# Four stages of a transformer megakernel: table warm-ups, merged key and query read-backs, moved slots and sends

**Trace summary.** One profiled execution on the slowest core, in us unless ns is written; L12 is line 12 of the kernel. 1 busy time (PEld: TensorE's weight loads), 2 busy tenths in 40 slices (PEclk: granted clock), 3 DMA queues, 4 the chain that ended last, 5 costly groups with the idle time before them and its releaser, 6 DMA issues. The chain is left out here.

```text
span 1267.4 us, 24602 instructions
## 1 busy us (share of the span) xinstructions
PE 1089.4 (86%) x6892; PEld 806.0 (64%) x6892; DVE 854.0 (67%) x2732; ACT 670.4 (53%) x1875; POOL 615.3 (49%) x750
## 2 busy tenths in 40 slices
PE   4588999999835999967899999999999826899978
PEld 2344555555325999953577777777777625799965
DVE  4565788887344766635768778787776535777758
ACT  2155777776612444424667677776877712344421
POOL 3123457667753000033565676777654744566630
PEclk8688999999967999978999999999999957999989
DMA  3367774453337565521100133131300133655544
GB/s 115 89 198 210 234 212 119 134 164 103 120 124 233 167 176 170 173 67 34 30 28 8 51 114 97 59 105 51 104 22 22 43 120 112 188 158 153 144 172 175
DMA packets 118580, 151.99 MB, mean 120 GB/s; under 512 B 13506, under 2 KB 103358, under 8 KB 117296
## 3 DMA queue, kind: packets, MB, share of 16 engines
q1 hardware_dynamic: 77360, 86.67, 23.0%
q0 software_dynamic: 14944, 37.64, 9.0%
q10 hardware_dynamic: 26144, 26.12, 6.5%
HBM read 78.35 MB, written 76.07 MB: 122 GB/s over the span
## 5 line engine op out<-in xcount | busy, mean ns | idle before, releaser
L1813 PE MATMUL f_experts_ps_g<-f_experts_rows_t,f_experts_stage 128*128 128x128 f32 x1536 | 207.7, 279 | 1.0 <-DVE f_experts_act_t L1883 0.5
L1813 PEld LDWEIGHTS f_experts_ps_g<-f_experts_rows_t,f_experts_stage 128*128 128x128 f32 x1536 | 191.1, 195 | 2.1 <-issue 0.9
L1377 POOL TENSOR_SCALAR g_w<-g_w,b_share 128x256 f32<-128x256 f32 x128 | 133.1, 1040 | 105.9 <-DVE b_share L1652 103.9
L1517 ACT ACTIVATE g_w<-b_ps_s,b_peak 128x256 f32<-128x256 f32 x256 | 119.4, 472 | 105.0 <-DVE b_peak L1659 104.1
L1108 DVE TENSOR_REDUCE a_row_max<-a_ps_m 128x2 bf16<-128x512 f32 (+1 forms) x192 | 129.5, 683 | 49.5 <-PE a_ps_m L880 48.5
L1009 ACT ACTIVATE a_probs<-a_ps_s 128x512 f32<-128x512 f32 x192 | 113.7, 603 | 80.4 <-PE a_ps_s L848 80.0
L1370 POOL DMA_INDIRECT b_got<-results,g_slot_out x64 | 69.4, 1085 | 170.4 <-POOLq L139 157.6
L815 POOL TENSOR_SCALAR_AFFINE_SELECT a_probs<-a_probs 128x512 f32<-128x512 f32 x128 | 85.9, 678 | 105.7 <-ACT a_probs L1009 104.9
L1416 PE MATMUL b_ps_s<-b_k_t,b_weights_q_t 128*128 128x256 f32 x512 | 134.2, 384 | 0.0
L1858 POOL DMA_INDIRECT chosen<-f_experts_res,f_experts_target x96 | 97.7, 1018 | 71.5 <-issue 48.6
L1839 ACT COPY f_experts_rows_t<-f_experts_ps_t 128x256 f32<-128x256 f32 x192 | 71.5, 372 | 113.6 <-PE f_experts_ps_t L1804 113.3
(11 more groups left out here) (317 smaller groups left out, 2444.6 us busy)
## 6 DMA issues: line engine op xcount, KB each, us to landing
slots_in<-a_zeros ACTq DMA_DIRECT2D x16, 1040.0 KB, 6.0
f_experts_rows<-slots_in SPq DMA_DIRECT2D x96, 130.0 KB, 2.3
f_experts_rows<-slots_in SPq DMA_DIRECT2D x96, 128.0 KB, 2.3
results<-f_experts_res SPq DMA_DIRECT2D x96, 128.0 KB, 2.2
g_w<-a_scratch SPq DMA_DIRECT2D x48, 192.0 KB
g_w<-in_w ACTq DMA_DIRECT2D x4, 2048.0 KB, 9.7
chosen<-b_zeros SPq DMA_DIRECT2D x8, 1024.0 KB
store_got<-chosen SPq DMA_DIRECT2D x8, 1024.0 KB, 10.6
```

The source lines that it names most:

```text
L1377: nc.gpsimd.tensor_scalar(probs[:, n % PROBS, 0], probs[:, n % PROBS, 0], share[:, n % SMALL, 0:1], None, ALU.mult).then_inc(p_scaled, 1)
L1517: last = nc.scalar.activation(probs[:, n % PROBS, c], ps_s[:, n % 2, c * T:(c + 1) * T], ACT.Exp, bias=peak[:, n % SMALL, c:c + 1], accum_ ...
L1813: last = nc.tensor.matmul(ps_g[:, j % 2, half * P:(half + 1) * P], stage[:, j % STAGES, k, half * INNER:(half + 1) * INNER], rows_t[:, j % ...
```

**Old kernel.**

- time, median of 3 runs: 1271.98 us (1269.98 to 1273.62)
- the profiled execution's own time: 1269.22 us
- its span in the profile: 1267.4 us
- TensorE busy: 1089.4 us (86%)
- VectorE busy: 854.0 us (67%)
- ScalarE busy: 670.4 us (53%)
- GpSimd busy: 615.3 us (49%)
- mean granted TensorE clock: 0.932

**Computes.**

```python
x = x + attn_a(layernorm(x))   # 32 heads of 8, 8 key heads, rotary, causal softmax
x = x + ffn(layernorm(x))      # rms norm, 32 experts, top 4, capacity, plus a shared expert
x = x + attn_b(layernorm(x))   # 16 heads of 128, low-rank queries and keys, softmax without a mask
x = x + ffn(layernorm(x))
# attn_a: scores = where(causal, -inf, q @ k.T) / sqrt(8); softmax(scores) @ v; @ Wo
# ffn:    x routed to its top 4 experts (rows beyond an expert's capacity dropped):
#         eo = (silu(buf @ w13[:, :I]) * (buf @ w13[:, I:])) @ w2; weighted sum per token
```

**Patch.**

- The first activation functions of A, B and the expert blocks are called once on a one-column tile `warm` at the start of ScalarE's program in each block, and A's first wait of ScalarE is moved to where the zeros are first used.
- On GpSimd in A, the fill of the spare key rows stands behind the first batch's root in place of ahead of it.
- Slot T1 of batch 0 goes from unit 12 to unit 8 of step -1, which puts it ahead of X (the turn of batch 1's normalised rows) and of batch 1's first projection.
- Keys are read back in 3 transfers of 24 partitions in place of 9 of 8, each half of the queries in 1 of 72 partitions in place of 3 of 24, with a source that repeats. The maxima of batch 0's first half are loaded ahead of batch 1's store and read-back.
- In A's router on VectorE `slots`, which releases the sends, stands ahead of `add_shared`, which adds the shared expert's output to x.
- In step 8 of B (the step of the last batch's roots) the sends of batch 6 stand at units 5 (one), 9 (one) and 12 (six) in place of one at each of units 5 to 12; the roots stand at units 8 and 11.
- In the expert blocks TensorE loads the expert numbers of 8 blocks before the turn of the first of them in place of after it.

```diff
--- before.py
+++ after.py
@@ -658,16 +658,20 @@
     MOVES = {2: (1, 1), 6: (0, 0), 14: (0, 1), 18: (1, 0)}
     FIRST, LAST = -3, B + 4
 
-    order = [(t, name) for t in range(FIRST, LAST) for v, name in SLOTS_OF.items() if 0 <= t - BEHIND[name] < B]
+    def slots_of(t):
+
+        return {**{v: name for v, name in SLOTS_OF.items() if name != "T1"}, 8: "T1"} if t == -1 else SLOTS_OF
+
+    order = [(t, name) for t in range(FIRST, LAST) for v, name in sorted(slots_of(t).items()) if 0 <= t - BEHIND[name] < B]
     bank_of = {(name, t - BEHIND[name]): n % 2 for n, (t, name) in enumerate(order)}
     taken = {(name, t - BEHIND[name]): n // 2 for n, (t, name) in enumerate(order)}
 
     def work_at(t, v):
 
-        if v not in SLOTS_OF:
+        if v not in slots_of(t):
             return None, None
-        b = t - BEHIND[SLOTS_OF[v]]
-        return (SLOTS_OF[v], b) if 0 <= b < B else (None, None)
+        b = t - BEHIND[slots_of(t)[v]]
+        return (slots_of(t)[v], b) if 0 <= b < B else (None, None)
 
     def slot_before(t, v):
         return (t, v - 1) if v else (t - 1, UNITS - 1)
@@ -692,6 +696,7 @@
         stats, mv, xn = m.sb("stats", [P, 2, 6]), m.sb("mv", [P, 2, 2]), m.sb("xn", [P, 2, D])
         minus_mean, veps, rstd, shift = (m.sb(n, [P, 2]) for n in ("minus_mean", "veps", "rstd", "shift"))
         w_qkv, w_o, zeros = m.sb("w_qkv", [P, KD, WQKV]), m.sb("w_o", [P, KD, D]), m.sb("zeros", [P, DW])
+        warm = m.sb("warm", [P, 1])
         ident_b, future_b = m.sb("ident_b", [P, P], BF16), m.sb("future_b", [P, P], BF16)
         x_t, ctx_n, ctx_t = m.sb("x_t", [P, KD, 2, P]), m.sb("ctx_n", [P, 2, HA, DA]), m.sb("ctx_t", [P, KD, 2, P])
         rotated, rest = m.sb("rotated", [P, DA, NQK]), m.sb("rest", [P, DA, NQK])
@@ -745,14 +750,13 @@
 
             def load_queries(b, half):
                 heads = slice(half * HA // 2, (half + 1) * HA // 2)
-                for n in range(SPLIT):
-                    sp.dma_start(q_t[n * 24:n * 24 + 24, b % 2, heads], rows(b)[:, heads]).then_inc(q_loaded[half][b % 2], 16)
+                every = rows(b)[:, heads].rearrange("(n r) h t -> n r h t", n=1).broadcast_to([SPLIT, SPLIT * DA, HA // 2, T])
+                sp.dma_start(q_t[0:KROWS, b % 2, heads], every).then_inc(q_loaded[half][b % 2], 16)
 
             def load_keys(b):
                 for n in range(SPLIT):
-                    for i in range(SPLIT):
-                        at = n * 24 + i * DA
-                        sp.dma_start(k_t[at:at + DA, b % K_RING], rows(b)[n * DA:n * DA + DA, HA:NQK]).then_inc(k_loaded[b % K_RING], 16)
+                    part = rows(b)[n * DA:n * DA + DA, HA:NQK].rearrange("(i r) h t -> i r h t", i=1).broadcast_to([SPLIT, DA, GA, T])
+                    sp.dma_start(k_t[n * SPLIT * DA:(n + 1) * SPLIT * DA, b % K_RING], part).then_inc(k_loaded[b % K_RING], 16)
 
             def load_maxima(b, half):
                 heads = slice(half * HA // 2, (half + 1) * HA // 2)
@@ -765,17 +769,19 @@
                     load_queries(t, 1)
                 if t >= 1:
                     load_maxima(t - 1, 1)
+                if t == 0:
+                    load_maxima(t, 0)
                 if t + 1 < B:
                     read(sp, ("T0", t + 1))
                     read(sp, ("T1", t + 1))
                     if t >= 1:
-                        sp.wait_ge(q_loaded[1][(t + 1) % 2], 16 * SPLIT * ((t - 1) // 2 + 1))
+                        sp.wait_ge(q_loaded[1][(t + 1) % 2], 16 * ((t - 1) // 2 + 1))
                     sp.dma_start(scratch[(t + 1) % 2].rearrange("(i p) t -> p i t", p=P), parts_t[:]).then_inc(stored, 16)
                     sp.wait_ge(stored, 16 * (t + 2))
                     load_keys(t + 1)
                     wait(sp, s_ready, (t - 1) * UNITS + HALF)
                     load_queries(t + 1, 0)
-                if 0 <= t < B:
+                if 0 < t < B:
                     load_maxima(t, 0)
             sp.wait_ge(w_o_loaded, 16)
             sp.wait_ge(s_ready, B * UNITS)
@@ -785,10 +791,6 @@
 
         @block.gpsimd
         def _(pool):
-            nc.gpsimd.memset(k_t[64:KROWS + 1].rearrange("p s g t -> p (s g t)"), -1.0).then_inc(keys_made, 1)
-
-            pool.wait_ge(keys_made, 1)
-
             def root(b):
 
                 pool.wait_ge(stats_ready, b * 2 + 2)
@@ -820,6 +822,10 @@
                         low(t + 2, 0)
                     if v == 20 and 0 <= t + 3 < B:
                         root(t + 3)
+                        if t == FIRST:
+                            pool.wait_ge(root_ready, 1)
+                            nc.gpsimd.memset(k_t[64:KROWS + 1].rearrange("p s g t -> p (s g t)"), -1.0).then_inc(keys_made, 1)
+                            pool.wait_ge(keys_made, 1)
                     if v == 16 and 0 <= t - 2 < B:
                         router.layer_root(pool, t - 2)
                     if v == 22 and 0 <= t - 2 < B:
@@ -866,9 +872,9 @@
 
 
                 if n == 0:
-                    pe.wait_ge(k_loaded[b % K_RING], 16 * SPLIT * SPLIT * (b // K_RING + 1))
+                    pe.wait_ge(k_loaded[b % K_RING], 16 * SPLIT * (b // K_RING + 1))
                 if n in (0, HALF):
-                    pe.wait_ge(q_loaded[n // HALF][b % 2], 16 * SPLIT * (b // 2 + 1))
+                    pe.wait_ge(q_loaded[n // HALF][b % 2], 16 * (b // 2 + 1))
                 group, c = n // 3, min(n % 3, 1)
                 reps = REP // (c + 1)
                 first = group * REP + (n % 3 == 2) * reps
@@ -961,6 +967,8 @@
                     e = (t - 4) * 8
                     nc.scalar.dma_start(g.w13[:, e:e + 8], dram["w13"][e:e + 8].rearrange("e (k p) f -> p e k f", p=P)).then_inc(g.w13_loaded, 16)
                 n = (t - 1) * 6 + v // 4
+                if n == 0 and v % 4 == 3:
+                    act.wait_ge(zeros_made, 1)
                 if 1 <= t <= 3 and v % 4 == 3 and n < CLEARS:
                     clear_slots(act, g, zeros, n)
 
@@ -1038,7 +1046,8 @@
                             router.firsts(act, t - 3)
                     bulk(t, v)
 
-            act.wait_ge(zeros_made, 1)
+            act.wait_ge(globals_made, 1)
+            nc.scalar.activation(warm[:], g.minus_half[:], ACT.Exp)
             for t in range(FIRST, LAST):
                 step(t)
             act.wait_ge(g.w13_loaded, 16 * 4)
@@ -1169,9 +1178,9 @@
                             read(dve, ("P", t - 3))
                             router.locate(dve, t - 3)
                         if v == 19:
+                            router.slots(dve, t - 3)
+                        if v == 21:
                             router.add_shared(dve, t - 3, ps_w[:, bank_of["D", t - 3]], left[bank_of["D", t - 3]])
-                        if v == 21:
-                            router.slots(dve, t - 3)
 
             for t in range(FIRST, LAST):
                 step(t)
@@ -1303,6 +1312,12 @@
         n = (t * HB + v - 7) // QUAD
         return (n, 0 if v % QUAD == 3 else 1) if 0 <= n < B * GROUPS else None
 
+    def sends_at(t, v):
+
+        if t == B:
+            return {5: (0,), 9: (1,), 12: range(2, 2 * TOPK)}.get(v, ())
+        return (v - 5,) if 5 <= v < 5 + 2 * TOPK else ()
+
     with ExitStack() as ctx:
         m = Memory(nc, ctx, "b")
         norm_buffers(m)
@@ -1398,8 +1414,9 @@
                         router.layer_root(pool, t - 1)
                     if v == 11 and 0 <= t - 1 < B:
                         router.rms_root(pool, t - 1)
-                    if 5 <= v < 5 + 2 * TOPK and 0 <= t - 2 < B:
-                        router.send(pool, t - 2, v - 5)
+                    if 0 <= t - 2 < B:
+                        for n in sends_at(t, v):
+                            router.send(pool, t - 2, n)
 
             for t in range(FIRST, LAST):
                 step(t)
@@ -1823,9 +1842,9 @@
 
             for t in range(BLOCKS + 2):
                 if t < BLOCKS:
-                    turn(t)
                     if t % RING == 0:
                         owners[t // RING] = table_lap(pe, g.owner, registers, t // RING, E - 1)
+                    turn(t)
                 if 0 <= t - 1 < BLOCKS:
                     gate_up(t - 1)
                 if t >= 2:
@@ -1843,6 +1862,7 @@
                 wait(act_e, act_ready, j - DEEP + 1)
                 nc.scalar.activation(silu[:, j % DEEP], ps_g[:, j % 2, 0:P], ACT.Silu).then_inc(silu_ready, 1)
 
+            nc.scalar.activation(warm[:], g.minus_half[:], ACT.Silu)
             for t in range(BLOCKS + 1):
                 if t < BLOCKS:
                     move_rows(t)
```

**After the run.** The edit cost 2.8% of the run time.

The changed kernel takes 1308.69 us (median of 4 runs, 1305.67 to 1310.97) against 1272.8 us for the kernel before beside it: a ratio of 1.028, 95% interval 1.0254 to 1.0310. It is slower by 36 us. The profiled execution has a span of 1306.8 us against 1267.4 (+39.4 us).

A forecast was written before the change was run, and what follows sets the result against it. TensorE was taken to bound the middle of the stages, with gains at the seams: 7.5 (head) + 1.5 (maxima) + 2 (end of A) + 3.5 (end of B) + 3 (experts) + 0.5 (exponential) = 18 us, so 1254 us, range 1244 to 1265.

The forecast's parts named there:

- the time for the queries to land: Head of A: TensorE waits 10.68 us for the queries; the same bytes must still arrive, so 2 us of gain counted.
- The rival: A's read-backs: repeated source on fewer DMA engines, keys and queries later, 3 us per batch, about 1278 us; slower 0.04.
- The key issues: Head of A: issuing keys falls from 3.02 us for 9 transfers to about 1 for 3.
- The ends of A and B: A: first send about 2 us sooner, slots ahead of add_shared; B: fewer sends ahead of the roots, about 3.5 us.
- The expert blocks: Expert blocks: a table load of 1.28 us hidden twice and part of a register load, 3 us together.
- B's first exponential: Block B, first exponential: a gain of at most 1 us, entered in the sum as 0.5.
- The head of A: Start of A: sooner first rows, store, key and query issues, about 7.5 us; maxima loaded earlier, 1.5 more.

**Why the prediction was wrong.**

The forecast was 1254 us, 18 us faster; measured were 1308.7 us, 36 us slower.

**The main cause.** Keys and queries are read back from DRAM in three copies over the partitions, and the change merged these reads into fewer transfers. Their source then has the three copies as its outermost dimension, and they are carried by 3 of the 16 DMA engines: while they run alone, the share of busy DMA engines stands at 0.19 (3 of 16) at 75 to 79 GB/s. In attention A TensorE's waits for the queries, and for the row of score maxima that is loaded behind these reads, rise by 33.4 us. From the first maxima to the last scores the mean granted clock falls with these waits from 0.95 to 0.88, and the same 1820 matmuls take 11.6 us longer. Together that is 45.0 of the 45.7 us that A lost. With only the read-backs put back as they were the kernel took 1266.2 us; with the merged read-backs alone, put into the kernel before, 1316.2 us; with merged transfers of the same number and size but the 24 (or 8) rows outermost, 1254.3 us. The Trainium skill (DMA: Bandwidth & Descriptors, "Why a DMA increments its semaphore by 16 and not by 1") says that a transfer runs on the largest number of engines up to 16 that divides the slowest dimension of both sides, and its "Rules for kernel authors" name a leading broadcast of c copies as one that is held to at most c engines. The trace agrees, with its share of 0.19 and 1032 packets under 512 B fewer.

**The step that failed: the time for the queries to land.** The prediction reasoned that the same bytes must still arrive, and counted 2 us of gain from fewer issues. The bytes were the same, the engines that carried them were not. From the first key issue to the first maxima it took 15.7 us where it had taken 10.7, so the 5 us by which the store and the key issues moved ahead were all lost: the first maxima start at 42.8 us in both traces. Fewer issues gained nothing there either: with all else changed, the same stretch took 8.7 us with the read-backs of before (27.40 to 36.06) and 8.6 us with the merged ones and the rows outermost (28.32 to 36.94).

**The rival was named and priced too low.** The prediction's strongest way to a slower kernel was this one: a repeated source on fewer engines, so that keys and queries land later in every batch, at 3 us for each of 8, with 4% for slower. That fewer engines carry them was right; the price was about half of what it cost. Between first maxima and last scores the changed kernel lost 45.7 us, 5.7 for each of 8 batches. And most of it was another wait than the one named: those for the queries, which stood at batch 0 alone before the change, grew by 7.9 us in all, those for the 8 KB row of maxima by 25.5 us, since the row stands behind the reads and lands 11.3 to 14.6 us after its issue in the six steps in which TensorE waits for it.

**The key issues.** Forecast: from 3.02 us for 9 transfers to about 1 for 3. Measured: 2.37 us, 0.8 each: a merged key transfer cost more than twice as much to issue as one of the old ones (3.02 / 9, 0.34 us), so the step gave 0.65 us in place of 2.

**The ends of A and B.** Forecast 2 and 3.5 us; measured 2.2 and 3.9 us between the last scores of the stage and the start of the next. These two steps held, and they repeat: in the four traces with these moves the stretch is 1.9 to 2.4 us shorter at the end of A and 3.6 to 3.9 us at the end of B than in the kernel before. The row of GpSimd's timeline that starts the rms root shows the second; first before (last scores of B at 1007.8 us), then after (1050.8):

```profile
1028.55 0.22 POOL L346 TENSOR_SCALAR b_r_meps<-b_r_ssq 128x2 f32<-128x2 f32 x1
```

```profile
1067.82 0.22 POOL L346 TENSOR_SCALAR b_r_meps<-b_r_ssq 128x2 f32<-128x2 f32 x1
```

It comes 17.0 us behind the last scores in place of 20.7.

**The expert blocks.** Forecast 3 us for two hidden table loads and part of a register load; measured 0.3 us up to the first scores of B (212.4 to 212.1 us from the start of f1), where all six traces lie between 212.1 and 213.5 us, and nothing in f2. The timeline of f1's start before the change shows that there was nothing to hide:

```profile
394.70 1.91 PE L1813 MATMUL f_experts_ps_g<-f_experts_rows_t,f_experts_stage 128*128 128x128 f32 x8
...
395.33 1.28 ACT L1844 ACT_TABLE_LOAD   x1
...
396.64 0.28 ACT L1844 ACTIVATE f_experts_silu<-f_experts_ps_g 128x128 f32<-128x128 f32 x1
```

The table load ends at 396.61 us, and so do the matmuls (394.70 + 1.91) whose result the activation needs: the load ran beside them and was off the path. In f2 both end at 1059.2 us. The prediction took the price of a load from the head of A, where it stood alone behind a wait. The half microsecond for B's first exponential cannot be told from the spread: from the first to the last scores of B the six traces took 407.2 to 410.1 us.

**The head of A.** Forecast 7.5 + 1.5 us. With the read-backs of before and all else changed, the first maxima did come 6.7 us sooner and the first scores 7.7 (69.3 to 61.6 us), but at the last scores 1.5 us were left. Most of what was given back can be read from that trace: between the first maxima and the last scores TensorE waited 4.9 us longer than in the kernel before, 2.3 of them for queries in the second step, and 2.0 for add_shared, which adds the shared expert's output to x. The change put add_shared behind slots, and a turn of batch parts waits until add_shared has read the bank that it needs. The kernel before has no such wait. This is the row of TensorE's waits with the old read-backs (line <- releaser: us in total, times, longest):

```profile
PE a_ps_w L914 <- DVE g_x L473: 2.0, 3, 0.7
```

So the move that gained some 2 us at the end of A cost some 2 us in A's steps; no run had this move alone. With the merged transfers' rows outermost 9.7 us were left at the last scores. There the maxima rows are issued sooner, since three key transfers and one query transfer take 3.4 us to issue in place of 6.7 in the third step of A's pipeline, and the waits for them fall from 8.8 to 2.6 us. That this kernel takes 1254.3 us, the figure forecast, is chance and a sum of other terms: the expert blocks gave less and A's steps more.

**What to carry to other kernels.**

Before several transfers are merged into one with a repeated source, ask which dimension is outermost on either side: a repeat of 3 in front turned transfers on 8 and 12 engines (by the packet counts) into transfers on 3, and cost 42.5 us (1308.69 against 1266.18); a merge into as many transfers with the rows in front gained 11.9 us (1266.18 to 1254.30). A DMA share that stood flat at three sixteenths was the sign of it, and the count of packets under 512 B agreed. Ask also what stands behind such transfers: most of the waiting here was for a row of 8 KB. And look at what an instruction that you mean to hide runs beside: a table load that ends together with the matmuls that its activation waits for, as here, is free already.

**What the runs showed of the hardware that was not expected.**

- Three DMA engines moved 75 to 79 GB/s, some 25 to 26 each, as long as they ran alone; with the keys on 3 engines and the queries on more, all together moved 140 GB/s at a share of 0.73, about 12 for each busy engine (140 / (0.73 x 16), an estimate).
- The keys, 288 KB of the 864 KB that stand ahead of a maxima row, cost 21.0 us when they alone were merged, and merging the queries 21.5 us more: the loss did not go by bytes.
- An issue on SyncE took 0.34 us for a key transfer of 8 partitions (3.02 us for 9) and 0.8 us for the merged one of 24 (2.37 us for 3), at the head of A.
